# One exponential per bank of scores in a four-layer cross-attention kernel, with new orders and banks

**Trace summary.** The page is one execution under the profiler, slowest core; times in us unless marked ns, Lnnn a source line. Parts: engine busy times, 40 slices in busy tenths (PEclk is TensorE's granted clock), DMA queues, the critical chain, the costliest instruction groups (busy, mean ns, idle before and its releaser), DMA issues.

```text
span 185.8 us, 5473 instructions; the slowest of 8 cores (181.7 to 185.8 us)
## 1 busy us (share of the span) xinstructions
PE 164.9 (89%) x2181; PEld 129.2 (70%) x2181; DVE 120.6 (65%) x267; ACT 121.2 (65%) x353; POOL 85.8 (46%) x94
## 2 busy tenths in 40 slices
PE   5979987998898885999998978999899998979994
PEld 1858676955474555975983767868887786868792
DVE  0062866999986627956378797785466667667441
ACT  2323799774886866787438659677925685838640
POOL 5000350994786585869999694109412100026100
PEclk9987999999999999999999999999999999999999
DMA  5999999949700007600099200000000000000001
GB/s 113 293 284 322 323 352 342 327 172 245 289 5 0 0 4 215 242 4 4 0 325 254 102 4 4 4 2 4 0 4 0 0 4 5 0 4 0 4 0 56
DMA packets 4122, 20.01 MB, mean 108 GB/s; under 512 B 705, under 2 KB 1666, under 8 KB 2178
## 3 DMA queue, kind: packets, MB, share of 16 engines
q1 hardware_dynamic: 4098, 19.67, 33.4%
HBM read 19.41 MB, written 0.26 MB: 106 GB/s over the span
## 4 chain that ended last, share of the span: by engine, by line
PE 41%; DVE 19%; ACT 19%; issue 9%; POOL 7%; DMA 2%; ACTq 0%; DVEq 0%; POOLq 0%
PE bank_A L397 14%; PE bank_B L397 8%; PE bank_D L397 4%; POOL wA L1814 3%; PE bank_C L397 3%; DVE wA L1536 3%; PE bank_A L719 3%; ACT bank_A L997 3%; DVE e L1477 2%; ACT wA L911 2%; DMA w<-in_first 2%; DVE mx L1462 2%; POOL k L344 2%; PE bank_A L531 2%; DVE k L1318 2%
## 5 line engine op out<-in xcount | busy, mean ns | idle before, releaser
L1814 POOL TENSOR_TENSOR wA<-wA 128x512 f16<-128x512 f32 x34 | 39.6, 1179 | 9.0 <-DVE wA L1536 5.4
L1820 POOL TENSOR_TENSOR stats<-stats,neghalf 128x1 f32<-128x1 f32 x8 | 4.4, 551 | 42.5 <-DVE stats L1326 42.5
L1814 POOL TENSOR_TENSOR wB<-wB 128x512 f16<-128x512 f32 x16 | 18.4, 1157 | 4.3 <-ACT wB L911 4.3
L1778 POOL TENSOR_TENSOR stats<-stats,neghalf 128x1 f32<-128x1 f32 x8 | 4.9, 617 | 25.5 <-ACT pT L923 25.5
L911 ACT ACTIVATE wB<-wB 128x512 f16<-128x512 f32 x24 | 14.5, 632 | 0.0
L911 ACT ACTIVATE wA<-wA 128x512 f16<-128x512 f32 x22 | 13.3, 623 | 1.4 <-DMA wA<-in_w 1.4
L1536 DVE CAST wA<-wA 128x512 f16<-128x512 f32 x18 | 11.8, 673 | 0.3 <-POOL wA L1814 0.3
L397 PE MATMUL bank_A<-wA,k 128*128 128x512 f16 x36 | 8.6, 379 | 0.4 <-DVE k L1526 0.4
L397 PE MATMUL bank_A<-wB,at 128*128 128x256 f16 x72 | 8.6, 272 | 0.1
L397 PEld LDWEIGHTS bank_D<-k,wA 128*128 128x128 f16 x144 | 8.2, 98 | 0.5
L397 PE MATMUL bank_D<-k,wA 128*128 128x128 f16 x144 | 8.5, 219 | 0.0
(11 more groups left out here) (350 smaller groups left out, 474.9 us busy)
## 6 DMA issues: line engine op xcount, KB each, us to landing
wA<-in_w SPq DMA_DIRECT2D x7, 1024.0 KB, 9.4
wB<-in_w SPq DMA_DIRECT2D x6, 1024.0 KB, 10.0
wA<-in_w SPq DMA_DIRECT2D x2, 1536.0 KB, 20.9
wA<-in_w SPq DMA_DIRECT2D x1, 768.0 KB, 17.4
w<-in_w_gate SPq DMA_DIRECT2D x1, 512.0 KB, 5.9
w<-in_first SPq DMA_DIRECT2D x1, 256.0 KB, 4.0
xT<-in_x_T SPq DMA_DIRECT2D x1, 256.0 KB, 4.2
x<-in_x_rows SPq DMA_DIRECT2D x1, 256.0 KB, 5.8
```

The lines of the kernel that those rows point to most:

```text
L1778: nc.gpsimd.tensor_tensor(stats[g][:, 9:10], stats[g][:, 6:7], neghalf[:], ALU.pow).then_inc(sems["r"], 1)
L1814: nc.gpsimd.tensor_tensor(lo, loaded_chunk(n, i), hi, ALU.subtract).then_inc(s_split[n], 1)
L1820: nc.gpsimd.tensor_tensor(stats[g][:, 9:10], stats[g][:, 8:9], neghalf[:], ALU.pow).then_inc(sM[g]["r"], 1)
```

**Timings so far.**

| | us |
|---|---|
| time, median of 2 runs | 187.33 (186.51 to 188.15) |
| the profiled execution: its own time | 187.62 |
| its span on the slowest core, core 0 | 185.8 (cores 181.7 to 185.8) |

**Reference program.**

```python
# layer 0
mem = ctx @ W_mem.T                                   # 64 x 256
attn = softmax(x @ mem.T / 16)
mc = attn @ mem
gate = sigmoid(concat(x, mc) @ W_gate.T + b)
x = rmsnorm(x + gate * mc)
# layer 1: 16 heads of 16, two sets of weights picked by token kind
x += dense(softmax(causal(rope(q) @ rope(k).T / 4)) @ v)
x += cdense(softmax(cq @ ck.T / sqrt(8)) @ cv)        # cross attention, 16 heads of 8
x += down(silu(gate(x)) * up(x))                      # inner width 688
# layers 2 and 3: 16 heads of 64, keys and values of the context
x += tanh(g_attn) * (softmax(q @ k.T / 8 + media_mask) @ v) @ Wo
x += tanh(g_ff) * gelu(layernorm(x) @ W1) @ W2        # inner width 1024
```

**Modification.**

- `BY_HEAD` is empty, so every bank of scores in layers 1 to 3 is done in one piece.
- Layer 0: ScalarE copies the keys' half of the memory (scaled by 1/16 there) and VectorE the values' half; the maximum is negated in its reduction, and the exponential needs no scale.
- New orders of the steps on all four compute engines, new uses of the banks, and fillers at other places: 17 in place of 25.

The attention part of layers 2 and 3 now mostly takes bank 0 ahead of bank 1. The order lists are cut to one part of TensorE's.

```diff
-BY_HEAD = {"second": (1,), "media": (1,)}
+BY_HEAD = {"second": (), "media": ()}
...
-FILLER = {("rope", 0): 2, ("v1.2", 0): 2, ("t1", 1): 2, ("v0.3", 0): 1, ("cd", 1): 1, ("q0.2", 1): 1, ("t1.2", 1): 2,
-          ("x2T.2", 0): 1, ("xT.3", 0): 1, ("xT.3", 1): 1, ("s0.3", 0): 1, ("q1.3", 1): 1, ("t1.3", 1): 2,
-          ("x2T.3", 0): 2, ("x2T.3", 1): 3, ("w10.3", 1): 2}
+FILLER = {("z", 1): 1, ("qT", 1): 1, ("cpv1", 0): 2, ("c0", 1): 2, ("x3T", 0): 2, ("gu0", 0): 3, ("w10.2", 1): 1,
+          ("t0.3", 0): 1, ("t1.3", 0): 1, ("pv0.3", 1): 3}
 
...
-                read(pe, "mem", g)
+                n, _, before, _ = counts["mem", g]
+                pe.wait_ge(drained[n], before + 1)
...
+                read(pe, "mem", g)
...
-                copy(mem[g], ps[:]).then_inc(done, 1)
+                nc.scalar.activation(mem[g][:, 0:D], ps[:, 0:D], ACT.Copy, scale=1.0 / 16.0).then_inc(done, 1)
...
-                act.wait_ge(s0[g]["nb"], 1)
+                act.wait_ge(s0[g]["max"], 1)
                 ps, _ = full(act, "s", g)
-                nc.scalar.activation(ps[:, 0:P], ps[:, 0:P], ACT.Exp, scale=1.0 / 16.0, bias=mx[0][g][:, 0, 1:2],
+                nc.scalar.activation(ps[:, 0:P], ps[:, 0:P], ACT.Exp, bias=mx[0][g][:, 0, 0:1],
                                      accum_out=mx[0][g][:, 1, 0:1]).then_inc(s0[g]["exp"], 1)
...
+            def l0_memory(g):
+                n, _, before, _ = counts["mem", g]
+                dve.wait_ge(drained[n], before + 1)
+                ps, done = full(dve, "mem", g)
+                nc.vector.tensor_copy(mem[g][:, D:2 * D], ps[:, D:2 * D]).then_inc(done, 1)
+
             def l0_max(g):
                 ps, _ = full(dve, "s", g)
-                nc.vector.tensor_reduce(mx[0][g][:, 0, 0:1], ps[:, 0:P], AX.X, ALU.max).then_inc(s0[g]["max"], 1)
-                dve.wait_ge(s0[g]["max"], 1)
-                nc.vector.tensor_scalar(mx[0][g][:, 0, 1:2], mx[0][g][:, 0, 0:1], -1.0 / 16.0, None, ALU.mult).then_inc(s0[g]["nb"], 1)
+                nc.vector.tensor_reduce(mx[0][g][:, 0, 0:1], ps[:, 0:P], AX.X, ALU.max, negate=True).then_inc(s0[g]["max"], 1)
 
             def l0_normalise(g):
                 dve.wait_ge(s0[g]["exp"], 1)
...
+            m_q(3, 0, 0)
             m_q(3, 0, 1)
-            m_q(3, 0, 0)
             m_xT(3, 1)
+            m_s(3, 0, 0)
             m_s(3, 0, 1)
-            m_s(3, 0, 0)
+            m_q(3, 1, 0)
             m_q(3, 1, 1)
-            m_q(3, 1, 0)
+            m_pT(3, 0, 0)
+            m_s(3, 1, 0)
+            m_pv(3, 0, 0)
+            m_s(3, 1, 1)
             m_pT(3, 0, 1)
-            m_s(3, 1, 1)
-            m_pT(3, 0, 0)
+            m_wo(3, 0, 0)
             m_pv(3, 0, 1)
-            m_pv(3, 0, 0)
-            m_s(3, 1, 0)
-            m_wo(3, 0, 0)
+            m_pT(3, 1, 0)
+            m_pv(3, 1, 0)
+            m_pT(3, 1, 1)
             m_wo(3, 0, 1)
-            m_pT(3, 1, 0)
-            m_pT(3, 1, 1)
-            m_pv(3, 1, 0)
...
```

In `BANK_USES` the second number of an entry is the tile, the third how many engines read the bank before it is free:

```diff
-    "A0": [("mem", 0, 1), ("s", 0, 1), ("t", 0, 1), ("mc", 0, 2), ("ckv", 1, 1), ("x2T", 0, 1), ("cq", 0, 1),
...
+    "A0": [("mem", 0, 2), ("s", 1, 1), ("ckv", 1, 1), ("v0.2", 1, 1), ("v", 1, 1), ("s1", 1, 1), ("t1", 1, 1),
...
+    "B0": [("mem", 1, 2), ("z", 1, 1), ("rope", 0, 1), ("v0.2", 0, 1), ("xT", 1, 1), ("qk0", 1, 1), ("kT", 1, 1),
...
```

More of the change, by code:

```diff
@@ L754, in _ @@
             l0_memory(0)
+            l0_scores(0)
             l0_memory(1)
-            l0_scores(0)
+            l0_probs(0)
+            l0_read(0)
             l0_scores(1)
-            l0_probs(0)
             l0_gate_x(0)
-            l0_read(0)
+            l0_gate(0)
+            l1_ckv(1)
+            l0_probs(1)
             l1_ckv(0)
-            l0_probs(1)
-            l0_gate(0)
             l0_read(1)
@@ L766, in _ @@
             l0_gate(1)
-            l1_ckv(1)
+            m_k(2, 0, 0)
+            m_v(2, 1, 0)
             setup_rope(0)
+            m_k(2, 1, 1)
+            m_v(2, 1, 1)
+            l1_xT(0)
             m_k(2, 0, 1)
-            m_v(2, 1, 1)
-            m_v(2, 1, 0)
-            l1_xT(0)
             m_v(2, 0, 1)
-            m_k(2, 1, 1)
-            m_k(2, 1, 0)
             m_v(2, 0, 0)
-            l1_xT(1)
             l1_qk(0, 0)
             l1_qk(0, 1)
+            l1_xT(1)
+            l1_qT(0, 0)
+            l1_v(0)
+            l1_qT(0, 1)
+            l1_qk(1, 0)
+            l1_s(0, 0)
             l1_qk(1, 1)
[L781 to L784, removed]
+            l1_qT(1, 0)
             l1_s(0, 1)
-            l1_s(0, 0)
             l1_qT(1, 1)
[L788 to L791, removed]
+            l1_v(1)
+            m_k(2, 1, 0)
             l1_s(1, 0)
-            l1_pT(0, 1)
             l1_pT(0, 0)
@@ L796, in _ @@
             l1_pv(0, 0)
+            l1_pT(0, 1)
+            l1_dense(0, 0)
             l1_pv(0, 1)
-            l1_dense(0, 0)
             l1_dense(0, 1)
-            l1_v(1)
-            m_k(3, 0, 0)
+            m_k(3, 1, 0)
             l1_pT(1, 0)
+            m_v(3, 1, 0)
+            m_v(3, 0, 0)
+            m_v(3, 1, 1)
             l1_x2T(0)
@@ L807, in _ @@
             l1_cs(0)
+            l1_dense(1, 0)
+            m_k(3, 1, 1)
             l1_pv(1, 1)
-            l1_dense(1, 0)
-            m_v(3, 0, 1)
+            m_k(3, 0, 1)
             l1_dense(1, 1)
             l1_cpT(0, 0)
-            m_v(3, 1, 0)
-            m_v(3, 1, 1)
+            m_v(3, 0, 1)
+            l1_cpv(0, 0)
             l1_cpT(0, 1)
-            l1_cpv(0, 0)
             l1_x2T(1)
             l1_cpv(0, 1)
+            l1_cq(1)
             l1_cd(0)
-            l1_cq(1)
-            m_k(3, 1, 0)
             l1_cs(1)
             l1_x3T(0)
-            m_k(2, 0, 0)
-            l1_gu(0, 1)
[L826 to L830, removed]
+            m_k(3, 0, 0)
+            l1_gu(0, 0)
+            l1_cpT(1, 0)
+            l1_cpT(1, 1)
+            l1_cpv(1, 0)
+            l1_cpv(1, 1)
+            l1_gu(0, 1)
             l1_cd(1)
@@ L843, in _ @@
             l1_down(1, 2)
+            m_q(2, 0, 0)
             m_q(2, 0, 1)
-            m_q(2, 0, 0)
+            m_s(2, 0, 0)
+            m_xT(2, 1)
             m_s(2, 0, 1)
-            m_xT(2, 1)
-            m_s(2, 0, 0)
             m_q(2, 1, 0)
             m_q(2, 1, 1)
+            m_pT(2, 0, 0)
+            m_s(2, 1, 0)
             m_pT(2, 0, 1)
-            m_s(2, 1, 0)
-            m_pT(2, 0, 0)
+            m_pv(2, 0, 0)
             m_pv(2, 0, 1)
-            m_pv(2, 0, 0)
             m_s(2, 1, 1)
+            m_pT(2, 1, 0)
             m_wo(2, 0, 0)
+            m_pv(2, 1, 0)
             m_wo(2, 0, 1)
-            m_pT(2, 1, 0)
             m_pT(2, 1, 1)
-            m_pv(2, 1, 0)
             m_pv(2, 1, 1)
+            m_wo(2, 1, 0)
             m_x2T(2, 0)
-            m_wo(2, 1, 0)
             m_wo(2, 1, 1)
@@ L1121, in _ @@
             l0_memory(0)
+            l0_exp(0)
+            l0_probs(0)
             l0_memory(1)
-            l0_exp(0)
             l0_exp(1)
-            l0_probs(0)
             l0_context(0)
+            l0_tanh(0)
+            l1_ckv(1)
+            l0_squares(0)
             l0_probs(1)
-            setup_gates()
-            l0_tanh(0)
             l1_ckv(0)
-            l0_context(1)
             kv_high(2, 0)
-            l0_squares(0)
+            l1_squares(0, 0)
             kv_high(2, 1)
@@ L1135, in _ @@
             kv_high(2, 2)
+            l0_context(1)
+            kv_high(2, 3)
+            l1_rows(0, 0)
             l0_tanh(1)
[L1137 to L1141, removed]
             w_high(4, 0)
             w_high(4, 1)
-            l1_squares(1, 0)
             w_high(4, 2)
             w_high(4, 3)
+            w_high(4, 4)
             l1_xT(0)
-            w_high(4, 4)
+            l0_squares(1)
@@ L1149, in _ @@
             w_high(4, 5)
+            m_v(2, 0, 1)
+            m_k(2, 1, 1)
+            l1_squares(1, 0)
+            m_v(2, 0, 0)
+            kv_high(3, 0)
             l1_rows(1, 0)
-            m_k(2, 1, 0)
-            m_v(2, 0, 0)
             l1_xT(1)
-            m_v(2, 0, 1)
-            kv_high(3, 0)
+            l1_qT(0)
+            l1_v(0)
             kv_high(3, 1)
+            l1_s(0, 0)
             kv_high(3, 2)
-            m_k(2, 1, 1)
+            m_v(2, 1, 0)
+            l1_qT(1)
@@ L1159, in _ @@
             kv_high(3, 3)
-            m_v(2, 1, 0)
+            l1_v(1)
+            l1_s(0, 1)
+            l1_pT(0, 0)
             m_v(2, 1, 1)
[L1162 to L1168, removed]
+            l1_pv(0, 0)
             l1_pT(0, 1)
-            m_k(3, 1, 1)
-            l1_pT(0, 0)
             l1_s(1, 0)
-            l1_pv(0, 0)
-            w_high(2, 0)
+            m_k(2, 0, 0)
@@ L1175, in _ @@
             l1_pv(0, 1)
             l1_s(1, 1)
+            m_k(2, 0, 1)
             l1_squares(0, 1)
-            l1_v(1)
+            l1_pT(1, 0)
             l1_rows(0, 1)
-            l1_pT(1, 0)
+            m_v(3, 0, 0)
```

(258 more changed lines are left out.)

59 lines of the change are left out of this document (16 added, 43 removed), and 45 rows, old and new, of the table BANK_USES.

**Predicted.** TensorE was taken to bound the kernel, busy 164.9 of 185.8 us. Softmax latency 1.2, fillers 1.5 and layer 0 0.4 us summed to 3.1 us, some 2.7 expected: 184.6 us, range 180.8 to 189.0.

**Outcome.** New time over old: 1.0113, so slower.

The changed kernel took 190.06 us (median of 27 runs, 187.42 to 191.47) against 186.56 us before (median of 26, 185.99 to 189.04). The ratio is 1.0113 with a 95% interval of 1.0080 to 1.0146: about 2.1 us slower. The ratio leaves disturbed runs out, in which some cores ran slower, so it is smaller than that of the two medians.

A forecast was written before the change was run, and what follows sets the result against it.

The forecast's parts named there:

- Neither engine sets the end, so I count nothing: All eight banks: ScalarE loses about 14 us of work, VectorE gets 11 us more (120.6 to about 132 of 185); counted as nothing.
- One bank gains 0.3 us of latency, four in the chain 1.2 us: Softmax: 2.38 us by head becomes 1.98 us plus two handovers, about 0.3 us gained per bank; four chain banks give 1.2 us.
- Eight fewer fillers give up to 1.5 us: TensorE's filler matmuls go from 25 to 17; three took 0.57 us in the chain, so eight fewer give 1.5 us at most.
- Layer 0 gives 0.4 us: Layer 0 loses a small VectorE operation (0.17 us) and shares its copy of 512 columns: an estimated 0.4 us.
- The new orders win or lose up to 2 us: The new orders of steps may win or lose 2 us either way, which the rows did not show; not in the sum.
- The way to the other side: Layers 2 and 3: TensorE idles longer, clock falls to 1.2 GHz, 8 us takes 16, about 192 us; slower by over 2%: 0.14.

**Why the prediction was wrong.**

It forecast 184.6 us, 1.5% faster; the kernel became 1.1% slower (ratio 1.0113, interval 1.0080 to 1.0146), and the median of 190.06 us lies above its range. Its base, 187.33 us from two runs, was 0.8 us above the 186.56 us of 26 runs; the ratio doesn't contain that. The median span of cores with a mean granted clock of 0.9985 or more, called the full-clock median below, went from 182.4 to 184.6 us.

**The main cause** is the VectorE work that the softmax in one piece adds, a shift of 0.70 us and a sum of 0.68 us for each of eight banks, in an order of steps that absorbs it only in part. With shift and sum left out of the changed kernel the full-clock median went from 184.6 to 183.2 us, and in a variant with one ScalarE step moved from 184.4 to 183.0 us: 1.4 of the 2.2 us, seen twice. Whether it is VectorE's time or the two more steps in the chain from scores to probabilities isn't separated there. The remaining 0.6 to 0.8 us stay with the new orders. Layer 3's attention alone still took 28.1 us on every core with shift and sum left out, against 27.5 us before; why isn't shown.

This split is one of two ways to read the runs. The one-piece form alone, in the old order, made the kernel 4.0% slower (full-clock median 188.7 us); the new orders with the old exponentials by head made it 3.1% slower (188.0 us). So each change costs some 6 us without the other, and in the new order the one-piece form is the better one by 3.4 us. The loss belongs to the pair. In the time of the slowest core the 1.4 us can't be seen: with shift and sum left out the ratio was 1.0101 (1.0044 to 1.0158).

Point by point:

- *"Neither engine sets the end, so I count nothing" for 11 us more on VectorE.* This is the step that failed, worth 1.4 us. It read 120.6 busy of 185 us as slack. In the old order VectorE has no slack in one stage: in layer 1's self-attention it works without a gap from 27.65 to 50.9 us, while its mean over the span is 65%. With the one-piece form alone, 4.1 us of added VectorE work there and in the first tile's cross-attention made the stretch 3.3 to 4.0 us longer on cores with a full clock. Sixteen VectorE operations on a scratch tile that no softmax waits for, 15.4 us in all, made the kernel before 7.3% slower (some 8 us by schedule on one core, the rest by lower clock). The Trainium skill, "PSUM — Partial Sum Buffer", section "Engine vs sequencer instructions", says that the queues of ScalarE, VectorE and GpSimd are strictly first in, first out; the traces agree: with the one-piece form alone VectorE's eviction of the cross-attention keys came behind the added work, and TensorE waited 1.49 us for it, where the kernel before shows no such wait. The changed kernel's new order takes the cost out of that stage (0.1 us there) and pays it later: 0.6 us in layer 1's cross-attention, 0.5 us in layer 2's attention and 0.2 us in layer 3's.
- *One bank gains 0.3 us of latency, four in the chain 1.2 us.* The single durations were right (0.59, 0.70 and 0.68 us after). The chain isn't a sum of them when the shift and the sum queue behind other VectorE work, and the gain hangs on the order: in the new one the one-piece form is 3.4 us better than the exponentials by head, in the old one 6.3 us worse.
- *Eight fewer fillers give up to 1.5 us.* Worth nothing: with all 25 taken out of the kernel before, the full-clock median stayed at 182.4 to 182.5 us. The fillers appeared in the chain of waits, but idle time took their place. What they hold up is the clock: without them 15 of 80 cores fell below 0.987, against 1 of 104 beside them, and the time rose by 0.5%.
- *Layer 0 gives 0.4 us.* The operation that it drops took 0.154 us, not 0.17. Nothing of the gain shows: with layer 0's arithmetic put back the first transposes of layer 1 started at 23.22 us against 23.20.
- *The new orders win or lose up to 2 us, unreadable, so taken as nothing.* Too narrow: with the exponentials by head they cost 5.6 us. One part was readable afterwards. They put the last product with layer 3's keys and values later, so the load of layer 3's next weights is issued at 69.5 us in place of 65.2, and ScalarE's conversion of them, ahead of the second tile's norm, waits 1.3 to 2.2 us for it on four of eight cores. With this one step moved, the uneven interval was 14.17 us on all cores, but the next was 0.45 us longer, and the ratio was 1.0069 (1.0035 to 1.0103), which overlaps that of the changed kernel.
- *The way to the other side, a clock that falls in layers 2 and 3 and gives 192 us.* The schedule lost 2.2 us at full clock, so this isn't the main cause, but it happened in small. In the profiled execution of the changed kernel the slowest core, behind a wait of 2.14 us, fell to 0.50 at 86 to 88 us and lost 1.7 us by it. With layer 0's arithmetic put back, with the ScalarE step moved, and with shift and sum left out, two or three of eight cores each fell between 104 and 120 us, and that stretch of layer 2's attention took 0.8 to 1.5 us longer than at full clock. In the kernel before no core's clock fell between 20 and 176 us.

What stays open: what in layer 3's attention costs the remaining 0.6 us in the new order, and why single cores of the kernels with the new order run layer 0 at 1.2 GHz for longer. With both edits together, shift and sum left out and the ScalarE step moved, five of six runs had a slowest core with a mean clock of 0.973, and the ratio was 1.0162 at a full-clock median of 183.0 us.

**What to carry to other kernels.**

Read slack from the stage and not from the span: list an engine's instructions over the stage and look for one idle note; where there was none here, 4.1 us of added work cost 3.3 to 4.0 us. A new order can move that cost to a later stage, so measure form and order together and each alone. Durations found in a chain are a gain only if the step behind them doesn't wait for something else: 25 fillers taken out gave nothing. When steps are reordered, follow what they release, a buffer and through it a load, and what stands behind the first user of that load in its queue.

**What the hardware showed that was not expected.**

- VectorE's 18 conversions of 512 columns had a median of 0.42 us, and the longest took 2.13 us (core 5 of the kernel before, from 35.29 us). GpSimd at that time:

```profile
33.37 3.76 POOL L344 TENSOR_TENSOR k<-kcT,cst 128x1024 f16<-128x1024 f16 x2
37.10 2.45 POOL L1814 TENSOR_TENSOR wA<-wA 128x512 f16<-128x512 f32 x2
```

Two GpSimd operations of 1.88 us run from 33.37 to about 37.1 us; the conversion, from 35.29 us, ended at 37.42 us. The Trainium skill, "SBUF — State Buffer", section "SBUF: two separate sides", calls the port pair of VectorE and GpSimd an exclusive lock, held for the whole instruction, for VectorE operations in a two-port mode; the trace agrees: the conversion ended 0.3 us behind the second GpSimd operation. Sixteen additions on VectorE scratch tiles in SBUF took 0.96 us each, in place of 0.69 us for their like on PSUM; whether for the same reason wasn't isolated.
- A core whose granted clock fell to 0.50 for 6 us and more in layer 0 ended about 5 us later (187.8 against 182.9 us) with a mean clock of 0.973, in the variant with shift and sum left out and the ScalarE step moved. The mean looks harmless, the time doesn't.
- A wait that a late weight load caused on one core cost twice: 1.7 us in its own interval, and 1.7 us in the next, where TensorE's granted clock had fallen to 0.50.
